# Moving the first value product behind a fourth group of factor products, and turning rows in two half buffers

## The chip, the cores and the metric

The kernel runs on one core of one Trainium2 chip. The metric is the device time of one execution in microseconds. All times below are microseconds unless marked ns. "Rows" are the 128 x 1024 slices of the first result on which everything behind works.

## The reference

```python
K = 2.0 * einsum('chn,hnl->chl', Cc, exp(dtA[:, :, None] * ell)).real      # (16, 128, 1024): first result h
h = K
y = layernorm(h)
h = h + attention(y, wq, wk, wv, wo)      # 32 heads of 32, causal, 16 batches of 128 rows
h = h + ffn_int8(layernorm(h), qweight_t, wscale, bias)
```

The first result is a sum of 64 damped waves per row. The kernel makes it as products of small factors (a fine table times a coarse one), normalises it and multiplies it by the value weights `wv` while later parts of it are still being made.

## The kernel before

The program has two blocks of engine queues, one after the other, with a barrier between them. This case is about the first block (to about 278) and the first 30 us of the second.

**Steps of the first block.** `for q in range(NCH)`, NCH = 16, stands in every engine's queue. In step q TensorE makes the factor products of group q (32 float32 matmuls, L791, `ps_k`), which ScalarE copies out in two evacuations (`evacuate`, L689, `kst`) and SP stores to `k_dram` (`group_stored`). VectorE makes the factors of group q ahead of that: five 128 x 1024 operations at L486, of which four read PSUM (`ps_t`) and one, the sum `wf<-wf`, reads SBUF twice. `ps_t` is filled by ScalarE (`copied(q)`), which needs the tables of the quarter that q is in: `first_angles`, `second_angles`, `block_angles`, then ScalarE's `sines`, then `step_tables` and `block_tables` on VectorE.

**Rows beside them.** With the groups of step n stored, `load_rows(n)` brings rows n back (into `kl` or `kl2`), `rows_statistics` (L201, L205) and GpSimd's `inverse_root` (L230) lead to `rows_normed` (L209), ScalarE and GpSimd split the result into a high and a low half-precision part in `xs` (`rows_high` L243, `rows_low` L248), and SP turns it by a DMA transpose into `xt` (`turn_rows`, L185) and stores it (`store_rows`). TensorE's `values(n)` multiplies `xt` by `wv`: for each half of the columns 24 matmuls of 512 columns (L268, `pj`), half 0 in full, then half 1. `values_high` (L254) and `values_low` (L261) take the two banks of `pj` out, and `values` of the next rows wait for that. `turn_rows(n)` waits until `values(n - 1)` has read the whole of `xt`.

**The order before.** In step q, from q = 3 on, TensorE runs `values(q - 3)` and then group q. VectorE runs in step q: `rows_statistics(q - 2)`, the factors with `rows_normed(q - 2)` in their midst, `values_low(q - 3, 0)`, a piece of tables where one is due, `values_low(q - 3, 1)`, and in steps 2, 7 and 11 `scale` of a weight matrix (L587 and five small operations behind it), for which ScalarE's `absolutes` and TensorE's `sums` (L773, in the midst of the group one step behind) must be done. From step 8 on ScalarE and GpSimd also split two weight tiles per step (`highs` L698/L700, `lows` L463) between `values_high(.., 0)` and `values_high(.., 1)`. So values 0 to 12 lie in the first block, 13 to 15 in the second.

**Second block.** It begins with `load_rows(15)`, rows 14 normed and turned into `ot`, values 13, 14 and 15, and goes on with queries, keys and attention of batch 0.

Of the kernel before, what the change touches and what calls it, by code (L numbers as in the profile page):

```python
# [14 lines left out]
P = 128  # L15
# [38 lines left out]
def vit_block(nc, x, log_dt, B, inv_A_real, A_imag, wq, wk, wv, wo, w8, wscale, bias, consts, out):  # L54
# [16 lines left out]
    with ExitStack() as ctx:  # L71
# [17 lines left out]
        def hs_(t, hf):  # L89
            return t[:, hf * HALF:(hf + 1) * HALF]  # L90
# [19 lines left out]
        xt = sb("xt", [P, 2, NA, P], F16)  # L110
# [13 lines left out]
        rows_loaded, x_rdy, x_high, x_low = sem("rows_loaded"), sem("x_rdy"), sem("x_high"), sem("x_low")  # L124
        rows_turned, x_stored = sems("rows_turned"), sem("x_stored")
        ones_set, v_full, v_high, v_low, v_stored = sem("ones_set"), sem("v_full"), sem("v_high"), sem("v_low"), sem("v_stored")
# [38 lines left out]
        def load_rows(sp, n, rows_):  # L165
# [8 lines left out]
            sp.dma_start(rows_, src[P * n:P * n + P]).then_inc(rows_loaded, 16)  # L174

        def turn_rows(sp, n, turned, halves):

            sp.wait_ge(x_low, n + 1)
            if n == 0:
                sp.wait_ge(abs_rdy, 2 * NA)  # L180
            elif n == LAST_ROWS:
                sp.wait_ge(v_full, 2 * (n - 1))
            elif n != NEXT_LAST:
                sp.wait_ge(v_full, 2 * n)
            sp.dma_start_transpose(turned.rearrange("p r k t -> p (r k) t"), halves).then_inc(rows_turned[n % 2], 16)  # L185
# [25 lines left out]
        def rows_statistics(dve, n, rows_):  # L211
            dve.wait_ge(rows_loaded, 16 * (n + 1))
            for hf in range(2):
                half_statistics(dve, n, 0, rows_, hf)
# [20 lines left out]
        def rows_high(act, n, rows_, halves):  # L235
# [4 lines left out]
            elif n != LAST_ROWS:  # L240
                act.wait_ge(x_stored, 16 * n)
                act.wait_ge(rows_turned[(n - 1) % 2], 16 * ((n - 1) // 2 + 1))
            act.activation(halves[:, 0:L], rows_, ACT.Copy).then_inc(x_high, 1)  # L243

        def rows_low(pool, n, rows_, halves):

            pool.wait_ge(x_high, n + 1)
            pool.tensor_tensor(halves[:, L:2 * L], rows_, halves[:, 0:L], ALU.subtract).then_inc(x_low, 1)  # L248
# [15 lines left out]
        def product(pe, m, hf, bank, high, low, full, ks=range(NA)):  # L264
# [4 lines left out]
            if NA - 1 in ks:  # L269
                last.then_inc(full, 1)  # L270

        def values(pe, n, turned, hf):

            pe.wait_ge(rows_turned[n % 2], 16 * (n // 2 + 1))
            if n == 0 and hf == 0:
                pe.wait_ge(tile_low, NA)
                pe.wait_ge(scale_rdy, 2)
            need(pe, v_low, 2 * (n - 1) + hf + 1)
            product(pe, V, hf, values_bank(n, hf), lambda k: turned[:, 0, k], lambda k: turned[:, 1, k], v_full)
# [3 lines left out]
        with ExitStack() as s12:  # L283
# [33 lines left out]
            out_stages = [kl[:], xs[:].rearrange("p r n -> p (r n)").bitcast(F32), xt[:].rearrange("p r k t -> p (r k t)").bitcast(F32),  # L317
# [42 lines left out]
            ABS_AT = {2: (16, 17), 3: (18, 19), 4: (20, 21), 5: (22, 23),  # L360
# [4 lines left out]
            SCALED_AT = {2: O, 7: K, 11: Q}  # L365
# [12 lines left out]
            def _(sp):  # L378
# [35 lines left out]
                for q in range(NCH):  # L414
                    if q >= 1:
                        load_rows(sp, q - 1, rows_of(q - 1))
                    if q >= 2:
                        turn_rows(sp, q - 2, xt[:], xs_rows)
                        store_rows(sp, q - 2, xs_rows)
                    group_stored(2 * q)  # L420
                    if q >= 3:
                        store_values(sp, q - 3)
                    group_stored(2 * q + 1)
                    if q >= 2 and q % 2 == 0 and q + 2 < NCH:
# [3 lines left out]
            def _(pool):  # L428
# [38 lines left out]
                for q in range(NCH):  # L467
                    if q >= 2:
                        inverse_root(pool, q - 2, 0)
                        rows_low(pool, q - 2, rows_of(q - 2), xs_rows)  # L470
# [3 lines left out]
            def _(dve):  # L474
# [140 lines left out]
                for q in range(NCH):  # L615
                    p, e, within = q // CP, q // 2, slice(q % 2 * HC, (q % 2 + 1) * HC)
                    if q >= 3:
                        rows_statistics(dve, q - 2, rows_of(q - 2))
# [1123 lines left out]
```

## Time and profile before

| | us |
|---|---|
| median of 3 runs | 981.36 (981.01 to 982.03) |
| the profiled execution, its own time | 984.21 |
| its span | 982.4 |
| TensorE busy | 883.7 (90% of the span) |
| VectorE, ScalarE, GpSimd busy | 731.1, 492.6, 478.7 |
| mean granted clock of TensorE | 0.967 of full speed |

An engine's busy share is a mean over stages; what a wait is worth has to be read from TensorE's order of time and from what ended each gap. A row of a timeline has start, duration, engine, line, operation, output and inputs, shape and count, and in brackets the idle time before it with what ended that.

### The profile page before, as it was taken

The numbers are of one execution on the slowest core, as the hardware profiler recorded it, in microseconds if no ns is written. First come the engines' busy times: TensorE is split into PE (matmuls) and PEld (weight loads), VectorE is DVE, ScalarE is ACT, GpSimd is POOL, SyncE is SP. The second block draws the span as 40 slices with busy tenths as digits, with TensorE's granted clock in tenths as the row PEclk, the third lists the DMA queues.
The fourth block names the chain that finished last, engine by engine and source line by source line (L and its number), as shares of the span: only waits on it lengthen the run. The fifth ranks groups of instructions, "written<-read, shape, count | busy, mean of one in ns | idle before, by whom it ended". The sixth has DMA issues, their size and how long they took to land.

```text
span 982.4 us, 18929 instructions
## 1 busy us (share of the span) xinstructions
PE 883.7 (90%) x6940; PEld 454.2 (46%) x6976; DVE 731.1 (74%) x1398; ACT 492.6 (50%) x1053; POOL 478.7 (49%) x531
## 2 busy tenths in 40 slices
PE   1638999999979996999999999999999999999864
PEld 0234555555544443454444444454445444544431
DVE  7998878986621566777787687777876877778675
ACT  6873435756521565555454555554554545545520
POOL 3172233657542444365464654654546546545541
PEclk9788999999999997999999999999999999999878
DMA  8926565575666777978988998788799878987952
GB/s 336 384 87 178 156 206 170 172 204 165 190 178 177 166 152 170 190 132 180 162 143 153 165 161 158 147 161 167 129 170 159 151 156 161 154 166 135 162 117 65
DMA packets 370459, 165.50 MB, mean 168 GB/s; under 512 B 324160, under 2 KB 352576, under 8 KB 370368
## 3 DMA queue, kind: packets, MB, share of 16 engines
q1 hardware_dynamic: 370368, 164.30, 75.8%
q8 instruction: 56, 0.92, 0.4%
q14 instruction: 35, 0.29, 0.1%
HBM read 50.87 MB, written 33.69 MB: 86 GB/s over the span
## 4 chain that ended last, share of the span: by engine, by line
PE 47%; DVE 10%; DMA 4%; POOL 3%; ACT 3%; issue 2%; SPq 2%; ACTq 0%; DVEq 0%
PE pj L268 37%; PE pj L1556 4%; DVE negmax L1230 2%; PE sc L1535 2%; DVE sc L1228 2%; DMA xt<-x_dram 1%; ACT pr L1414 1%; DMA xs<-x_dram 1%; PE ops L268 1%; PE ops L1545 1%; POOL wt L1084 1%; PE ops L1547 1%; PE ops L1546 1%; POOL qs L1084 1%; SPq L946 1%
## 5 line engine op out<-in xcount | busy, mean ns | idle before, releaser
L268 PE MATMUL pj<-wt,xt 128*128 128x512 f16 x1440 | 325.1, 382 | 22.9 <-DMA xt<-xs 18.6
L1084 POOL TENSOR_TENSOR wt<-pr,wt 128x512 f16<-128x512 f32 x128 | 152.5, 1192 | 212.3 <-ACT wt L1418 212.3
L1414 ACT ACTIVATE pr<-sc,negmax 128x128 f32<-128x128 f32 x512 | 145.8, 368 | 218.5 <-DVE negmax L1232 218.2
L268 PEld LDWEIGHTS pj<-wt,xt 128*128 128x128 f16 x1440 | 137.4, 98 | 186.2 <-DMA xt<-xs 21.2
L268 PE MATMUL pj<-wt,ot 128*128 128x512 f16 x768 | 177.0, 385 | 1.9 <-DMA ot<-xs 1.9
L268 PE MATMUL pj<-wt,xs 128*128 128x512 f16 x768 | 173.2, 379 | 2.7 <-DMA xs<-x_dram 1.6
L1084 POOL TENSOR_TENSOR qs<-qr,qs 128x512 f16<-128x512 f32 x64 | 88.5, 1382 | 74.5 <-ACT qs L1407 69.3
L268 PEld LDWEIGHTS pj<-wt,ot 128*128 128x128 f16 x768 | 73.4, 99 | 88.3 <-issue 5.2
L268 PEld LDWEIGHTS pj<-wt,xs 128*128 128x128 f16 x768 | 72.1, 97 | 85.5 <-issue 1.8
L1228 DVE TENSOR_TENSOR sc<-sc,cst 128x512 f32<-128x512 f32 x128 | 87.9, 687 | 6.3 <-PE sc L1535 5.8
L1230 DVE TENSOR_REDUCE negmax<-sc 128x4 f32<-128x512 f32 x128 | 88.5, 691 | 4.4
L1208 DVE SCALAR_TENSOR_TENSOR qr<-pj,coef,sinp 128x256 f32<-128x256 f32 x64 | 30.7, 480 | 76.5 <-ACT sinp L1395 40.8
L1418 ACT ACTIVATE wt<-pr 128x512 f16<-128x512 f32 x128 | 80.6, 630 | 4.0
L230 POOL TENSOR_TENSOR st<-st,cst 128x1 f32<-128x1 f32 x128 | 36.2, 283 | 80.8 <-DVE st L205 73.1
L463 POOL TENSOR_TENSOR wt<-wt 128x1024 f16<-128x1024 f32 x24 | 54.2, 2266 | 34.8 <-ACT wt L700 34.7
L1545 PE MATMUL ops<-vh,wt 128*128 128x33 f16 x512 | 52.3, 179 | 11.2 <-DVE o L1242 5.6
L1556 PE MATMUL pj<-wf,q8t 128*128 128x512 bf16 x213 | 52.6, 390 | 8.0 <-DMA q8t<-wt 6.2
L248 POOL TENSOR_TENSOR xs<-kl,xs 128x1024 f16<-128x1024 f32 x15 | 39.7, 2649 | 39.9 <-ACT xs L243 39.9
L791 PE MATMUL ps_k<-wf,fa 128*128 128x128 f32 x256 | 52.1, 287 | 5.8 <-DVE wt L486 5.8
L261 DVE SCALAR_TENSOR_TENSOR vl<-pj,vh 128x512 f16<-128x512 f32 x30 | 20.6, 687 | 49.0 <-ACT vh L254 48.8
L1545 PEld LDWEIGHTS ops<-vh,wt 128*128 128x128 f16 x512 | 43.2, 96 | 25.6 <-DMA wt<-wt 7.6
L791 PE MATMUL ps_k<-wf,wt 128*128 128x128 f32 x256 | 51.6, 285 | 0.0
(174 smaller groups left out, 1355.6 us busy)
## 6 DMA issues: line engine op xcount, KB each, us to landing
kl<-k_dram SPq DMA_DIRECT2D x22, 512.0 KB, 3.3
k_dram<-kst SPq DMA_DIRECT2D x32, 256.0 KB, 3.4
x_dram<-xs SPq DMA_DIRECT2D x15, 512.0 KB, 3.6
vh_dram<-vh SPq DMA_DIRECT2D x16, 264.0 KB, 3.6
vh<-vh_dram SPq DMA_DIRECT2D x32, 132.0 KB, 2.6
wt<-in_L_attn_wv SPq DMA_DIRECT2D x8, 512.0 KB, 8.3
wt<-in_L_attn_wk SPq DMA_DIRECT2D x8, 512.0 KB, 15.1
wt<-in_L_attn_wq SPq DMA_DIRECT2D x8, 512.0 KB, 10.4
```

Of the source, the lines that this page charges most:

```text
L230: pool.tensor_tensor(*step).then_inc(pch, 1)
L248: pool.tensor_tensor(halves[:, L:2 * L], rows_, halves[:, 0:L], ALU.subtract).then_inc(x_low, 1)
L268: last = pe.matmul(bank, a(k), wt[:, m, k, hf, part], start=(k, n) == (0, 0), stop=(k, n) == (NA - 1, 2))
L463: pool.tensor_tensor(dst[:, :, 1], staged(j).rearrange("p (f n) -> p f n", f=2), dst[:, :, 0], ALU.subtract).then_inc(tile_low, 1)
L791: last = pe.matmul(o, f[:, q % 2, h].rearrange("p c a -> p (c a)"), mags[:, q % 2, h].rearrange("p s t -> p (s t)"), start=f is fa, stop=f ...
L1084: pool.tensor_tensor(out_, full, high, ALU.subtract).then_inc(done, 1)
L1228: dve.tensor_tensor(s4, s4, mask.unsqueeze(1).to_broadcast([P, 4, P]), ALU.add).then_inc(masked, 1)
L1230: dve.tensor_reduce(negmax[:, w], s4, AX_X, ALU.max, negate=True).then_inc(max_found, 1)
L1414: last = act.activation(pr[:, g % 2, j], sc[:, w % 4, j], ACT.Exp, bias=negmax[:, w, j:j + 1])
L1418: act.activation(psp[:, g % 3, 0], pr[:, g % 2].rearrange("p j t -> p (j t)"), ACT.Copy).then_inc(ph_rdy, 1)
L1545: pe.matmul(oview[:, g % 2, at:at + HD + 1], pt[:, g % 3, 0, j], vh[:, h], start=True, stop=False)
L1556: last = pe.matmul(ffn_bank(b, hf), q8t[:, k], wf[:, k, hf * HALF:(hf + 1) * HALF], start=k == 0, stop=k == NA - 1)
```

## The change

TensorE gets four groups of factor products (0 to 3) ahead of the first value product, which moves from step 3 to step 4. With it every `values`, `rows_statistics`, `rows_normed`, `rows_high`, `rows_low` and `turn_rows` stands one step later, and values 12 stand behind the last group, at the end of the first block. Rows 0 are normed in step 3, the tables of the second quarter are finished in step 4 ahead of that step's factors, and the absolutes of `wk` and the scale of `wo` move by a step.

`xt` is split into two halves by columns, `[P, 2 (half), 2 (high, low), 4, P]`. Each half is turned by a DMA of its own with its own semaphore, and the first half may be overwritten when `values` of the rows before has done its first part (`v_half`). For that the product runs in parts: half the rows of `wv` for both banks of `pj`, then the other half. In the second block values 13 still wait for the second half of `xt`, which SP turns as its first act there, once values 12 are done.

```diff
+            if n == LAST_ROWS:
+                sp.wait_ge(v_full, 2 * (n - 1))
+                sp.dma_start_transpose(turned..., halves).then_inc(last_turned, 16)
+                return
+            for f in fs:
+                if 0 < n < NEXT_LAST:
+                    if f == 0:
+                        sp.wait_ge(v_half, n)
+                    else:
+                        sp.wait_ge(v_full, 2 * n)
+                sp.dma_start_transpose(turned[:, f]..., hs_(halves, f, L)).then_inc(rows_turned[f], 16)
...
+        def values_in_parts(pe, n, turned):
+            for part in range(2):
+                for hf in range(2):
+                    last = values(pe, n, turned, hf, range(4 * part, 4 * part + 4))
+                if part == 0:
+                    last.then_inc(v_half, 1)
...
-            ABS_AT = {2: (16, 17), 3: (18, 19), 4: (20, 21), 5: (22, 23),
+            ABS_AT = {3: (16, 17), 4: (18, 19), 5: (20, 21), 6: (22, 23),
-            SCALED_AT = {2: O, 7: K, 11: Q}
+            SCALED_AT = {3: O, 7: K, 11: Q}
... SyncE
+                    if q in (1, 2):
                         load_rows(sp, q - 1, rows_of(q - 1))
+                    if q >= 4:
+                        load_rows(sp, q - 2, rows_of(q - 2))
+                        turn_rows(sp, q - 3, xt[:], xs_rows, range(2) if q < NCH else range(1))
+                        store_rows(sp, q - 3, xs_rows)
+                    if q == NCH:
+                        break
                     group_stored(2 * q)
+                    if q >= 4:
+                        store_values(sp, q - 4)
                     group_stored(2 * q + 1)
+                    if q == 3:
+                        turn_rows(sp, 0, xt[:], xs_rows)
+                        store_rows(sp, 0, xs_rows)
... GpSimd
+                for q in range(NCH + 1):
+                    if q >= 3:
+                        inverse_root(pool, q - 3, 0)
+                        rows_low(pool, q - 3, rows_of(q - 3), xs_rows)
... VectorE (factors(q): as before, with rows_normed(q - 3) in it from q = 4)
+                    if q >= 4:
+                        rows_statistics(dve, q - 3, rows_of(q - 3))
+                    if q == 4:
                         step_tables(1)
                         block_tables(1)
+                    factors(q)
+                    if q >= 4:
+                        values_low(dve, q - 4, 0)
+                    if q == 3:
+                        rows_statistics(dve, 0, rows_of(0))
                         first_angles(1)
+                        rows_normed(dve, 0, rows_of(0))
                         second_angles(1)
                         block_angles(1)
...
+                    if q >= 4:
+                        values_low(dve, q - 4, 1)
+                rows_statistics(dve, NCH - 3, rows_of(NCH - 3))
+                rows_normed(dve, NCH - 3, rows_of(NCH - 3))
+                values_low(dve, NCH - 4, 0)
... ScalarE
+                    if q >= 4:
+                        rows_high(act, q - 3, rows_of(q - 3), xs_rows)
+                        values_high(act, q - 4, 0)
                         highs(tiles)
+                        values_high(act, q - 4, 1)
                     evacuate(2 * q)
                     if q == 3:
+                        rows_high(act, 0, rows_of(0), xs_rows)
                     evacuate(2 * q + 1)
+                    if q == 3:
                         sines(1)
+                        copied(4)
+                        copied(5)
... TensorE
+                    if q >= 4:
+                        values_in_parts(pe, q - 4, xt)
                     (group q)
+                values_in_parts(pe, NCH - 4, xt)
... SyncE, second block
+            turn_rows(sp, NCH - 3, xt[:], xs_rows, range(1, 2))
             load_rows(sp, LAST_ROWS, last_rows)
+            store_values(sp, NCH - 4)
```

## Rows read from the trace of the kernel before

**Rows 1.** Waits by engine and line, 40 to 345: us in total, times, longest.
```profile
PE pj L268 <- DMA xt<-xs: 18.6, 8, 14.0
...
PE ps_k L791 <- DVE wt L486: 5.8, 4, 3.6
```

**Rows 2.** Timeline of TensorE around the first value products.
```profile
77.22 12.93 PE L268 MATMUL pj<-wt,xt 128*128 128x512 f16 x48 [14.04 <-DMA xt<-xs]
...
94.66 10.53 PE L268 MATMUL pj<-wt,xt 128*128 128x512 f16 x48
...
105.03 0.38 PE L791 MATMUL ps_k<-wf,fa 128*128 128x128 f32 x2
...
109.65 1.68 PE L268 MATMUL pj<-wt,xt 128*128 128x512 f16 x7
```

**Rows 3.** Timeline of TensorE, steps 11 to 15 and second block.
```profile
211.01 0.49 PE L791 MATMUL ps_k<-wf,fa 128*128 128x128 f32 x2 [0.41 <-DVE wt L486]
...
216.21 1.04 PE L268 MATMUL pj<-wt,xt 128*128 128x512 f16 x4 [0.50 <-DMA xt<-xs]
...
261.12 10.53 PE L268 MATMUL pj<-wt,xt 128*128 128x512 f16 x48 [0.88 <-DMA xt<-xs]
...
278.50 10.52 PE L268 MATMUL pj<-wt,xt 128*128 128x512 f16 x48 [3.28 <-PEq L283]
...
290.89 10.53 PE L268 MATMUL pj<-wt,ot 128*128 128x512 f16 x48 [1.87 <-DMA ot<-xs]
```

**Rows 4.** Timeline of VectorE, 57 to 87 (steps 2 and 3).
```profile
57.58 1.48 DVE L486 TENSOR_TENSOR wt<-wk,cst 128x512 f32<-128x512 f32 x1
...
68.63 0.81 DVE L209 TENSOR_SCALAR kl<-kl,st 128x1024 f32<-128x1024 f32 x1 [0.90 <-POOL st L233]
...
70.48 0.68 DVE L587 TENSOR_REDUCE allmx<-pj 128x1 f32<-128x512 f32 x1
...
72.03 1.27 DVE L201 BATCH_NORM_STATS2 st<-kl 128x6 f32<-128x512 f32 x2
...
75.84 0.81 DVE L209 TENSOR_SCALAR kl<-kl,st 128x1024 f32<-128x1024 f32 x1
...
79.97 2.23 DVE L483 SCALAR_TENSOR_TENSOR qtab<-wt,stab 128x512 f32<-128x512 f32 x1
...
86.93 0.69 DVE L261 SCALAR_TENSOR_TENSOR vl<-pj,vh 128x512 f16<-128x512 f32 x1
```

**Rows 5.** Timeline of VectorE, angles of step 4, then steps 8 to 11.
```profile
101.28 0.68 DVE L486 TENSOR_TENSOR wt<-wk,cst 128x512 f32<-128x512 f32 x1
...
106.10 0.68 DVE L261 SCALAR_TENSOR_TENSOR vl<-pj,vh 128x512 f16<-128x512 f32 x1
...
154.70 1.21 DVE L486 TENSOR_TENSOR wf<-ps_t,qtab 128x1024 f32<-128x1024 f32 x1
...
161.20 0.68 DVE L261 SCALAR_TENSOR_TENSOR vl<-pj,vh 128x512 f16<-128x512 f32 x1
...
172.66 1.18 DVE L486 TENSOR_TENSOR wf<-ps_t,qtab 128x1024 f32<-128x1024 f32 x1
...
204.38 1.18 DVE L486 TENSOR_TENSOR wf<-ps_t,qtab 128x1024 f32<-128x1024 f32 x1
```

**Rows 6.** SyncE's queue: the first turn, the first block's last issue.
```profile
72.75 1.88 SPq L185 DMA_TRANSPOSE xt<-xs  x1
...
277.05 0.77 SPq L412 DMA_DIRECT2D k_dram<-kst  x1
```

**Rows 7.** DMA issues: kind, count, median us from issue to landing.
```profile
qt<-qs SPq DMA_TRANSPOSE x32, 3.2
...
kt<-qs SPq DMA_TRANSPOSE x32, 3.7
```

**Rows 8.** Windows: busy by engine, TensorE's granted clock (PEclk), DMA share.
```profile
57.70:62.00 4.30, 4.29 (x23) 4.29 (x24) 4.23 (x3) 4.06 (x4) 3.97 (x3) 0.60 0.63 179
...
77.00:82.00 5.00, 4.78 (x12) 1.71 (x13) 5.00 (x4) 1.06 (x1) 2.12 (x1) 0.50 0.84 256
```

More of the change, by code:

```diff
@@ L270, in product, with values @@
                 last.then_inc(full, 1)
-        def values(pe, n, turned, hf):
-            pe.wait_ge(rows_turned[n % 2], 16 * (n // 2 + 1))
-            if n == 0 and hf == 0:
+            return last
+        def values(pe, n, turned, hf, ks=range(NA)):
+            if n == LAST_ROWS:
+                pe.wait_ge(last_turned, 16)
+            else:
+                for f in sorted({k // 4 for k in ks}):
+                    pe.wait_ge(rows_turned[f], 16 * (n + 1))
+            if n == 0 and hf == 0 and 0 in ks:
                 pe.wait_ge(tile_low, NA)
                 pe.wait_ge(scale_rdy, 2)
-            need(pe, v_low, 2 * (n - 1) + hf + 1)
-            product(pe, V, hf, values_bank(n, hf), lambda k: turned[:, 0, k], lambda k: turned[:, 1, k], v_full)
+            if 0 in ks:
+                need(pe, v_low, 2 * (n - 1) + hf + 1)
+            return product(pe, V, hf, values_bank(n, hf), lambda k: turned[:, k // 4, 0, k % 4], lambda k: turned[:, k // 4, 1, k % 4], v_full, ks)
+        def values_in_parts(pe, n, turned):
[4 more added lines that the diff above has]
+                    last.then_inc(v_half, 1)
         xs_rows = xs[:].rearrange("p r n -> p (r n)")
@@ L613, in _, with factors @@
                 scale(V)
[L615 to L618, printed above, removed]
+                def factors(q):
+                    e, within = q // 2, slice(q % 2 * HC, (q % 2 + 1) * HC)
                     if q % 2 == 0:
@@ L779, in _ @@
                 for q in range(NCH):
-                    if q >= 3:
-                        for hf in range(2):
-                            values(pe, q - 3, xt, hf)
+                    if q >= 4:
+                        values_in_parts(pe, q - 4, xt)
                     pe.wait_ge(f1_rdy, 2 * (q + 1))
@@ L909, in normed_turned @@
                     sp.wait_ge(x_stored, 16 * NCH)
-                    sp.wait_ge(rows_turned[NEXT_LAST % 2], 16 * (NEXT_LAST // 2 + 1))
+                    for half in rows_turned:
+                        sp.wait_ge(half, 16 * (NEXT_LAST + 1))
                 elif b == 1:
@@ L1565, in _ @@
             for hf in range(2):
[L1566 removed]
+                values(pe, NEXT_LAST, ot, hf)
             first, second = range(4), range(4, NA)
```

88 lines of the change are left out of this document (35 added, 53 removed).

## The prediction

> **What bounds the kernel now.** I read the view by line, the waits of the first 345 us, then the timelines of TensorE, VectorE, GpSimd, ScalarE and SyncE's queue for the first block. Behind it the change alters only addresses (the order of the blocks in `xt` and `xs`), so what counts is when TensorE gets through value products 13 and 14; all behind hangs on that and is shifted with it.
>
> Of TensorE's waits before that point the largest is for turned rows, 18.6 us in 8 waits, one of them 14.0 [rows 1]: the first value product waits from the end of group 2 until `xt` lands at 77.22 [rows 2]. It then runs slowly: the next group starts 12.8 later, while product 1 takes 105.03 - 94.66 = 10.37 [rows 2]; the clock is 0.50 in that stretch, the lower of its two levels (1.2 and 2.4 GHz), after a long idle time [rows 8]. The seven other waits are below 0.9: 0.50 at 216.21, 0.88 at 261.12, and 0.86 for the two products between them [rows 3]. In the second block 3.28 go to the barrier and 1.87 to rows 14 [rows 3]. A step with `sums` (a group of 4.62 and a product of 10.37) takes 109.65 - 94.66 = 14.99 [rows 2].
>
> The second thing to see is VectorE. In steps 8 to 10 it hardly rests. The start of its factors goes from 154.70 to 172.66, 17.96 us, and then to 204.38 for two more steps, 31.72 [rows 5]. That is longer than TensorE's 14.99, and group 11 waits for its factors, 0.41 at 211.01 [rows 3]. The cause stands in the rows: an operation of 512 elements with two SBUF inputs takes 0.68 [rows 5] or, where GpSimd subtracts beside it, 2.23 [rows 4]. From step 8 on GpSimd has two weight tiles a step.
>
> **The change part by part.** The work of TensorE is the same; I compare instants with equal work done.
>
> *The start.* VectorE is free at 57.58 [rows 4]. Now the factors of group 3 come there. Factors with `rows_normed` take 161.20 - 154.70 = 6.5 [rows 5], without it (0.81 at 75.84 [rows 4]) 5.7; the sum of two SBUF tiles falls beside GpSimd's `lows` and I add 1.9 for it (2.23 against 0.68 is 1.6; a tile subtract in full would be about 2.2). So they end at 65.2, and group 3 runs in the gap. The statistics of rows 0 start there; from statistics to normed rows it was 75.84 - 72.03 = 3.8 [rows 4], which gives 69.0, against 68.63 before [rows 4]. The turn then goes out at 72.75 + 0.4 = 73.15 [rows 6]. Half a buffer is as large as the turns of queries and keys, 3.2 and 3.7 to landing [rows 7]; with 3.2 product 0 starts at 76.35, and, as slow as before, ends at 89.15. With it group 3 is done, which it was at 94.66 before [rows 2]: up to 5.5 gained.
>
> But group 4 needs factors, and step 4 has the tables of the second quarter ahead of them. From rows 0 normed (69.0): normed rows, block angles and scale, 72.03 - 68.63 = 3.4 [rows 4]; the second angles, 1.9 as my share of the 4.8 for all three sets [rows 5]; one operation blocked by GpSimd's subtract of rows 0, 2.0; statistics of rows 1, 1.4 (1.27 in the row at 72.03 [rows 4] and the aggregate). Then both tables, 86.93 - 79.97 = 7.0 less the 1.6 by which the first was blocked, so 5.4 [rows 4]; ScalarE's copy of as many elements, which I put at half of the 0.81 of a 1024-element operation [rows 4], 0.4; factors, 6.5. Together 69.0 + 3.4 + 1.9 + 2.0 + 1.4 + 5.4 + 0.4 + 6.5 = 90.0. So VectorE is last, by 0.9. The gain at this point is 94.66 - 90.0 = **4.7**; bounds 3.1 (one more blocked operation) and 5.5.
>
> *Steps 4 to 7.* Three steps of 14.99 from 90.0 bring the end of value product 3, in step 7, to 135.0. In step 5 the factors end at 90.0 and two `values_low` (0.6 each), 4.8 of angles, 1.4 and 6.5, so 103.9, and TensorE wants them at 105.0: no wait, slack 1.1. In steps 6 and 7 VectorE needs 6.5 + 1.4 + 1.2 and under 3.5 of tables, less than 14.99.
>
> *Steps 7 to 11.* `absolutes` of `wk` are a step later, so `scale(K)` in step 7 now waits for `sums` in the midst of group 7, which I put at 2.8 into that group (half of 4.62, and the sums). Then scale, 72.03 - 70.48 = 1.55 [rows 4], and statistics, 1.4: the factors of step 8 start at 140.8. The product in parts finishes bank 0 after 36 of 48 matmuls instead of 24, so `values_low(4, 0)` waits at the factors' end for another 0.6. With the old pitches [rows 5] the factors of step 11 start at 140.8 + 17.96 + 0.6 + 31.72 = 191.1 and group 11 at 197.6. Before, it started at 211.01 with one product more behind it [rows 3]: 211.01 - 10.37 - 197.6 = **3.0** gained. So 1.7 of the gain is given back, as TensorE, whose DMA waits in those steps are gone, now waits for VectorE (about 2.7 in all: four groups and four products from 135.0 would end at 195.0). It waits in two places: `values_low(.., 1)`, behind the tables, holds up the second bank of the next product, and factors hold up groups 9 to 11. If VectorE's pitch could shrink this would vanish; if the later `values_low(.., 0)` pushes one more operation of angles or tables under GpSimd's subtracts, it costs about 2.1 each time.
>
> *Steps 11 to 15.* No tables; VectorE has slack, and ScalarE, which takes bank 1 only after its `highs`, delays `values_low(.., 1)` into that slack. The first half turned during the product removes the waits 0.50, 0.86, 0.86 and 0.88 [rows 3]: **3.1**. The two issues of a turn cost SyncE no more than the one, and what stands behind them there (store of rows, store of the group, store of values) waited for the same product before. Half turns that collide with these stores could land at 4 or 5 us instead of 3.2; the second half has 3.7 for the group and 5.2 for the first part as cover, so I cost that at nothing.
>
> *The barrier.* Before, the block ended with SyncE's issue at 277.05 + 0.77 = 277.82 [rows 6] and TensorE started 0.7 later; the two idle times are 3.28 + 1.87 = 5.15 [rows 3]. Now the last to reach the barrier is TensorE with product 12, started right behind group 15 with its rows turned. Behind it come 0.7 for the barrier, and SyncE issues the second half of rows 13, which nothing covers: 3.2, up to 3.7 [rows 7]. That is an idle time of 3.9 (to 4.4). Rows 14 are loaded earlier than before and normed during product 13, so the 1.87 vanishes: gain **1.2**. Rows 15, the store of them and `x` of batch 0 lose the cover of that 1.87; I take no wait there, and at worst 1.9.
>
> By the Trainium skill (DMA: Bandwidth & Descriptors, Anatomy of one DMA) a transfer costs about 2.0 us fixed and its bytes at 436 GB/s, which for the 256 KB of a half is an estimate of 2.6 us, 0.6 less than the row. The idle time would then be 3.3 and the whole gain 0.6 larger. That fit is for DMAs from GpSimd's queue, and the turns of this trace took longer, so I keep the row.
>
> *Sum.* 4.7 - 1.7 + 3.1 + 1.2 = 7.3. The profiled execution of before took 984.21; with 7.3 off, 976.9. It stands 2.85 above the median of the runs, 981.36, so the forecast is **974.1**.
>
> **Rivals.**
> *VectorE does not hold TensorE up in steps 8 to 11* (A2). Its operations drift against GpSimd's as they are free to, and some of the blocking goes. For it: the block is by chance of timing. Against it: 17.96 and 31.72 with no rest between [rows 5]. Gain 7.3 + 2.7 = 10.0: 971.4.
> *The clock or the start is dearer* (A3). TensorE fell to a granted clock of 0.60 after an idle time in step 2 and 0.50 after the long one [rows 8]; it did not after the 3.28 at the barrier, since product 13 took 10.52 [rows 3]. Now that idle time is 3.9. If the clock falls there, product 13 loses 12.8 - 10.4 = 2.4: gain 4.9, 976.5.
> The Trainium skill (TensorE: Matmul & The Clock Gate, What's actually happening) has the gate look at the recent activity of the engine on a raster of its own, so that the same idle time may or may not bring the lower level; by it this rival could come in some executions and not in others.
> *Nothing is left* (A4). Group 4 starts at 91.6 or later, steps 8 to 10 take one blocked operation more in two of them (4.2), and the cover of rows 15 is missed: gain under 2, 980.
> *Slower* (A5), one mechanism: the later `values_low(.., 0)` puts more of VectorE's two-input operations of angles and tables under GpSimd's subtracts. Each costs about 2.1 in steps in which VectorE has no slack. It decides from the fifth on, 7.3 + 2.0 = 9.3 against 5 x 2.1 = 10.5: 984.6. Against it: VectorE's operation gets its turn after each subtract, and GpSimd has three a step, so this asks for nearly two more in each of steps 8 to 10.
>
> **How the numbers follow.** The main case has 0.52 (its own range 972.3 to 976.0), A2 0.17, A3 0.14, A4 0.10, A5 0.07. Faster by over 0.2% (under 979.4; 0.2% is about what a measurement of this kernel can tell from no change) are the first three and a little of A4: 0.84; within 0.2% 0.10, slower 0.06. The range from 970.8 to 978.8 holds the main case, nearly all of A2 and A3, and leaves out the rest.
>
> **What the profile after would show.** TensorE: group 3 near 65, an idle time of 7 to 9 before product 0, product 0 at 76.3 and slow, group 4 at 90.0 with a short wait for VectorE; no wait for `xt` in steps 5 to 15; waits for `vl` and for factors in steps 8 to 11, some 2.7 in sum; group 11 at 197.6; product 13 after 3.9 idle near 269.5; product 14 with no wait. VectorE busy without rest from 57 to 90, and the pitch of its factors in steps 8 to 11 at 18.6 and 15.9. The forecast is wrong in its first term if group 4 starts before 89 or after 92, in its second if group 11 doesn't wait for VectorE, in its last if rows 13 land late or product 14 or the first queries wait.

## The result and the profile after

The changed kernel took 975.93 us (median of 5, 973.67 to 977.71) where the kernel before took 981.03 (5 runs, 980.88 to 982.03): a ratio of 0.9941, 95% interval 0.9926 to 0.9957. Timed again beside the kernel before it gave 975.44 (6 runs) against 982.46 (11 runs), 0.9934 (0.9912 to 0.9957). The medians put it 5.1 and 7.0 us below the kernel before, and both intervals leave out 1; the forecast was 974.1. The profiled execution took 977.71, its span 975.7, against 984.21 and 982.4.

TensorE's timeline of the first block shows where that comes from. Lines have moved: L282 is the value product, L834 the group, L520 an operation of VectorE on two tensors, L275 `values_low`, which writes `vl`.

```profile
63.13 0.79 PE L834 MATMUL ps_k<-wf,fa 128*128 128x128 f32 x2 [3.77 <-DVE wt L520]
...
76.55 13.30 PE L282 MATMUL pj<-wt,xt 128*128 128x512 f16 x48 [7.03 <-DMA xt<-xs]
89.95 0.49 PE L834 MATMUL ps_k<-wf,fa 128*128 128x128 f32 x2
...
94.49 10.52 PE L282 MATMUL pj<-wt,xt 128*128 128x512 f16 x48
...
153.65 2.75 PE L282 MATMUL pj<-wt,xt 128*128 128x512 f16 x12
157.41 7.93 PE L282 MATMUL pj<-wt,xt 128*128 128x512 f16 x36 [1.01 <-DVE vl L275]
...
172.76 7.93 PE L282 MATMUL pj<-wt,xt 128*128 128x512 f16 x36 [0.21 <-DVE vl L275]
...
188.93 7.93 PE L282 MATMUL pj<-wt,xt 128*128 128x512 f16 x36 [1.02 <-DVE vl L275]
196.78 0.49 PE L834 MATMUL ps_k<-wf,fa 128*128 128x128 f32 x2
201.31 10.52 PE L282 MATMUL pj<-wt,xt 128*128 128x512 f16 x48
211.67 0.38 PE L834 MATMUL ps_k<-wf,fa 128*128 128x128 f32 x2
...
271.17 13.26 PE L282 MATMUL pj<-wt,xt 128*128 128x512 f16 x48 [3.62 <-DMA xt<-xs]
284.27 10.52 PE L282 MATMUL pj<-wt,ot 128*128 128x512 f16 x48
```

Group 3 stands in the old gap of 14.04 [rows 2], and group 4 follows product 0 at 89.95. Products 5, 6 and 7 (the split rows at 153.65, 169.80 and 185.15) stop in their midst for a `pj` bank that VectorE, still at the end of its steps 8, 9 and 10, has not yet taken out. From group 11 on no idle time is shown until the barrier. There, product 13 is idle for 3.62 and then takes 13.10 instead of 10.36; product 14 no longer waits.

The waits between 40 and 345 (us in total, times, longest) are to be read beside [rows 1]:

```profile
PE pj L282 <- DMA xt<-xs: 10.6, 2, 7.0
...
PE ps_k L834 <- DVE wt L520: 7.9, 3, 3.8
...
PE pj L282 <- DVE vl L275: 2.2, 3, 1.0
```

Eight waits for turned rows have become two, and one kind is new, the 2.2 for `vl`. Windows around products 0 and 13 (length, busy time of PE, PEld, DVE, ACT and POOL with the number of instructions, then the granted clock, the DMA share and GB/s):

```profile
76.50:82.00 5.50, 5.45 (x13) 1.94 (x14) 5.29 (x13) 0.00 (x0) 3.29 (x7) 0.50 0.69 215
267.90:271.00 3.10, 0.00 (x0) 0.00 (x0) 2.66 (x9) 0.60 (x1) 1.13 (x4) 0.82 0.89 215
271.20:275.00 3.80, 3.80 (x10) 1.33 (x11) 1.94 (x3) 1.06 (x1) 1.55 (x4) 0.50 0.80 267
275.00:284.00 9.00, 9.00 (x39) 3.95 (x38) 1.77 (x4) 0.60 (x1) 2.67 (x8) 0.90 0.50 117
```

After the idle time at the barrier the clock is at its lower level: 10 matmuls in 3.80, where about 17 fit at full clock (48 take 10.36). The chain that ended last names what the idle time is made of:

```profile
268.02 3.06 DMA xt<-xs
271.08 0.09 issue
271.17 23.62 PE pj L282 x96
```

The second half of rows 13 is on its way for 3.06 with nothing beside it on TensorE.

From the start of product 14 to the end of the span it is 691.5 before (982.4 - 290.89) and 691.4 after (975.7 - 284.27). The change acts ahead of that instant, so the instants below carry the account. Over all twelve profiles that remainder lies between 689.9 and 691.7, a scatter of 1.8, of which 1.3 stands between two executions of the changed kernel alone.

### The profile page after: what moved, and what is told of

Read it like the earlier page. It is cut to its first block, busy times and chain, and to the rows that moved or that the text cites. A ratio compares the mean times of both kernels' runs of the same rounds, so it can differ in the third digit from the quotient of the medians.

```text
span 975.7 us, 18995 instructions
## 1 busy us (share of the span) xinstructions
PE 889.5 (91%) x6976; PEld 456.4 (47%) x6976; DVE 726.2 (74%) x1398; ACT 492.7 (51%) x1053; POOL 485.1 (50%) x531
## 4 chain that ended last, share of the span: by engine, by line
PE 50%; DVE 9%; DMA 4%; ACT 3%; POOL 3%; issue 2%; SPq 1%; ACTq 0%; DVEq 0%
PE pj L282 40%; PE pj L1605 4%; PE sc L1584 2%; DVE negmax L1277 2%; DVE sc L1275 1%; DMA xt<-x_dram 1%; ACT pr L1462 1%; PE ops L282 1%; PE ops L1594 1%; POOL wt L1131 1%; PE ops L1596 1%; PE ops L1595 1%; DMA xs<-x_dram 1%; POOL qs L1131 1%; DVE quant L1236 1%
## 5 line engine op out<-in xcount | busy, mean ns | idle before, releaser
L282 PE MATMUL pj<-wt,xt 128*128 128x512 f16 x1440 | 328.1, 384 | 14.2 <-DMA xt<-xs 10.6
L282 PEld LDWEIGHTS pj<-wt,xt 128*128 128x128 f16 x1440 | 139.0, 99 | 178.1 <-issue 18.1
L282 PE MATMUL pj<-wt,xs 128*128 128x512 f16 x768 | 174.9, 381 | 3.3 <-DVE qr L1257 2.0
L282 PE MATMUL pj<-wt,ot 128*128 128x512 f16 x768 | 175.7, 383 | 0.1
L282 PEld LDWEIGHTS pj<-wt,xs 128*128 128x128 f16 x768 | 72.6, 98 | 87.4 <-issue 3.6
L282 PEld LDWEIGHTS pj<-wt,ot 128*128 128x128 f16 x768 | 73.1, 98 | 85.4 <-issue 3.5
L1605 PE MATMUL pj<-wf,q8t 128*128 128x512 bf16 x240 | 58.4, 389 | 6.2 <-DMA q8t<-wt 6.2
L262 POOL TENSOR_TENSOR xs<-kl,xs 128x1024 f16<-128x1024 f32 x15 | 43.6, 2905 | 34.6 <-ACT xs L257 34.6
L834 PE MATMUL ps_k<-wf,fa 128*128 128x128 f32 x256 | 53.2, 291 | 8.0 <-DVE wt L520 7.9
L275 DVE SCALAR_TENSOR_TENSOR vl<-pj,vh 128x512 f16<-128x512 f32 x30 | 20.6, 687 | 48.8 <-ACT vh L268 48.6
L834 PE MATMUL ps_k<-wf,wt 128*128 128x128 f32 x256 | 52.2, 287 | 0.0
```

The costliest lines, as they stand in the source:

```text
L262: pool.tensor_tensor(both(halves, 1), split(rows_), both(halves, 0), ALU.subtract).then_inc(x_low, 1)
L282: last = pe.matmul(bank, a(k), wt[:, m, k, hf, part], start=(k, n) == (0, 0), stop=(k, n) == (NA - 1, 2))
L834: last = pe.matmul(o, f[:, q % 2, h].rearrange("p c a -> p (c a)"), mags[:, q % 2, h].rearrange("p s t -> p (s t)"), start=f is fa, stop=f ...
L1605: last = pe.matmul(ffn_bank(b, hf), q8t[:, k], wf[:, k, hf * HALF:(hf + 1) * HALF], start=k == 0, stop=k == NA - 1)
```

## The experiments

All were timed beside the kernel before, in three comparisons: the first holds the changed kernel again, the 13 matmuls, product 13 in parts and the tables (kernel before 982.46); the second the absolutes, the late half turns, the order with half turns and the best version (981.67); the third the order with a whole turn and the halves alone (982.02). Across comparisons the ratios are to be compared, not the medians. In each, what is not in the diff is the changed kernel, and the result is computed in full.

| kernel | median us (range) | ratio to before (95%) | product 14 starts |
|---|---|---|---|
| before | 982.46 (11 runs), 981.67 (12), 982.02 (17) | | 290.89 |
| changed, again | 975.44 (973.33 to 977.89) | 0.9934 (0.9912 to 0.9957) | 283.23 |
| 13 matmuls ahead of product 13 | 971.63 (969.78 to 974.51) | 0.9896 (0.9874 to 0.9919) | 281.60 |
| product 13 in parts | 974.07 (972.98 to 978.03) | 0.9926 (0.9902 to 0.9949) | 280.94 |
| tables a step earlier | 973.81 (971.77 to 975.20) | 0.9917 (0.9894 to 0.9941) | 281.06 |
| absolutes of `wk` a step earlier | 974.64 (974.11 to 979.25) | 0.9937 (0.9916 to 0.9957) | 283.43 |
| both half turns late | 976.48 (974.22 to 979.55) | 0.9949 (0.9931 to 0.9967) | 283.21 |
| order alone, two half turns | 985.15 (984.68 to 986.73) | 1.0039 (1.0026 to 1.0053) | 292.96 |
| order alone, one whole turn | 983.22 (980.18 to 984.61) | 1.0006 (0.9994 to 1.0018) | 290.02 |
| halves alone, old order | 977.86 (976.98 to 978.65) | 0.9957 (0.9943 to 0.9972) | 284.66 |
| best version | 970.25 (969.47 to 970.68) | 0.9883 (0.9867 to 0.9899) | 277.16 |

**The changed kernel again.**

> The changed kernel itself, once more beside the kernels it is compared with here. Theory: the clock gate decides at the barrier. In the first profile product 13 began after an idle time of 3.6 us and took 13.1 instead of 10.4, and the five runs lie 4 us apart, where those of the kernel before lie 1.2 apart. If the gate falls in some executions and not in others, the runs here again spread over about 3 to 4 us, with a median near 976. Rival: the spread comes from elsewhere (a DMA, the chip) and will not be tied to product 13.

The first block repeats: product 0 at 76.54, group 4 at 89.95, product 13 at 271.18 after 3.65 idle. Product 13 took 12.05 this time, 1.7 over 10.36 instead of 2.7. The single runs spread over 4 to 5 us, and the kernel before over 6 in the same comparison, so the spread need not come from product 13. Between the two profiles of the changed kernel 1.05 of the difference lies in product 13 and 1.3 behind the start of product 14 (691.4 against 690.2 to the end).

**Is it the clock at the barrier?** Product 13 kept whole, with 13 matmuls of nobody's use ahead of it, whose inputs are there already:

```diff
+            for n in range(13):
+                pe.matmul(ops[:, 1].rearrange("p k t -> p (k t)"), wt[:, V, 0, 0, 0, 0:P], wt[:, V, 0, 1, 0], start=True, stop=True)
```

> Thirteen matmuls of 512 columns whose result nobody uses stand at the head of TensorE's second block, 2.8 us of work in the 3.6 us in which it waits for the second half of rows 13. Theory of the clock: product 13 starts at the same time as in the changed kernel but takes 10.4 instead of 13.1, so the time falls by up to 2.7 us where the clock fell, about 1.5 in the median, and the runs lie closer together. Rival (product 13 was slow for another reason than the clock, or the gate falls anyhow): no difference, or 0 to 0.5 us slower where the extra matmuls overrun the wait.

TensorE's timeline and the windows of this kernel (columns as above):

```profile
268.05 2.96 PE L1612 MATMUL ops<-wt 128*128 128x512 f16 x13 [0.45 <-PEq L311]
271.24 10.52 PE L282 MATMUL pj<-wt,xt 128*128 128x512 f16 x48 [0.23 <-issue]
281.60 10.52 PE L282 MATMUL pj<-wt,ot 128*128 128x512 f16 x48
```

```profile
267.90:271.00 3.10, 2.95 (x13) 1.20 (x13) 2.65 (x9) 0.60 (x1) 1.11 (x4) 1.00 0.90 218
271.20:281.60 10.40, 10.36 (x49) 4.73 (x49) 3.81 (x6) 1.66 (x2) 4.27 (x11) 1.00 0.73 201
```

Product 13 starts at the same time and is done in 10.36 at a granted clock of 1.00, beside the same work of the other engines. So it is shown that the late transfer costs more than its 3 us, because the clock falls behind it: 2.74 in the profile of after, 1.69 in that of the second run. The median is 3.8 lower, where I expected about 1.5; the intervals overlap, and the profiles don't explain the rest.

**Product 13 in parts**, so that its first part uses the half turned long before:

```diff
-            for hf in range(2):
-                values(pe, NCH - 3, xt, hf)
+            for part in range(2):
+                for hf in range(2):
+                    values(pe, NCH - 3, xt, hf, range(4 * part, 4 * part + 4))
```

> Value product 13, the first of the second block, runs in parts like those before it, so that only its first half has to be there when it starts; the second half lands beside it. Theory (the uncovered half turn and the clock behind it cost the change most of what it leaves lying): product 13 starts under 1 us after product 12 instead of 3.6, saves 2.7 to 3.0 of idle time, and keeps the full clock, which saves another 2.7 where it fell: 3 us below the changed kernel at least and 5.7 at most, so 970 to 973, and a smaller spread. Rival (what follows the barrier is set by rows 14 or 15, not by TensorE): product 14 or the first queries wait instead, and less than 1.5 us is left.

```profile
268.17 10.53 PE L282 MATMUL pj<-wt,xt 128*128 128x512 f16 x48 [0.70 <-DMA xt<-xs]
280.94 10.52 PE L282 MATMUL pj<-wt,ot 128*128 128x512 f16 x48 [2.24 <-issue]
```

The second half lands under the first part. Product 13 starts 3.0 earlier and is 2.74 shorter than in the profile of after, but product 14 starts only 3.33 earlier; the rest, 2.4, is in a wait ahead of it: rows 14 are now late, as they were before the change (1.87 in [rows 3]). The idle time and the slow product of after had covered that. The median is 1.4 below that of the changed kernel, outside the 970 to 973 that I expected and with intervals that overlap; the rival of the expectation is what came.

Rows 14 also are turned in two halves now, while product 14 runs whole and needs both at its start. Here the turn goes out at 275.95 and product 14 starts 4.99 later; the whole turn before took 4.52 (286.37 to 290.89). The first half takes 3.2 to land, so with product 14 in parts too it could have started up to 1.8 earlier, an estimate (275.95 + 3.2 against 280.94) that no run tests.

**Does VectorE hold TensorE up in steps 8 to 10?** Angles and tables of the last quarter one step earlier (steps 7, 8 and 9 instead of 8, 9 and 10):

```diff
-                        if q % CP == 0:
-                            first_angles(p + 1)
...
+                    if q in (4, 7):
+                        first_angles(q // 3 + 1)
...
+                    if q in (5, 8):
+                        step_tables(q // 3 + 1)
+                    if q in (6, 9):
+                        block_tables(q // 3)
...
-                    if q % CP == 0 and 0 < q // CP < PARTS - 1:
-                        sines(q // CP + 1)
+                    if q in (4, 7):
+                        sines(q // 3 + 1)
```

> The last set of tables is made one step earlier: its angles (and their sines) in step 7, where GpSimd has no weight tiles, step tables in step 8, block tables in step 9; nothing in step 10. Theory (VectorE is the bound in steps 8 to 10, since its operations with two SBUF inputs wait behind GpSimd's subtracts): the three waits of TensorE for values_low there, 1.01, 0.21 and 1.02 in the profile, and the 0.1 at each factor group vanish but for some tenths: 2.0 us less, group 11 near 194.8 instead of 196.8. Rival (those waits only stand in for another one, of ScalarE or of a turn): the same 2 us come back as other waits in the same steps and nothing is gained.

VectorE's timeline in after, from the angles of step 8 to the last of the factors of group 11:

```profile
148.07 0.68 DVE L520 TENSOR_TENSOR wt<-wk,cst 128x512 f32<-128x512 f32 x1
...
149.86 2.37 DVE L520 TENSOR_TENSOR wt<-wk,cst 128x256 f32<-128x256 f32 x1
152.26 2.10 DVE L531 TENSOR_SCALAR wt<-wt,cst 128x256 f32<-128x256 f32 x1
...
158.62 1.18 DVE L520 TENSOR_TENSOR wf<-ps_t,qtab 128x1024 f32<-128x1024 f32 x1
...
166.66 2.51 DVE L520 TENSOR_TENSOR stab<-wt,stab 128x512 f32<-128x512 f32 x1
169.09 2.35 DVE L520 TENSOR_TENSOR tabs<-wt,tabs 128x256 f32<-128x256 f32 x1
...
181.74 2.25 DVE L520 TENSOR_TENSOR wt<-wt,tabs 128x256 f32<-128x256 f32 x1
184.02 2.23 DVE L520 TENSOR_TENSOR tabs<-wt,wk 128x256 f32<-128x256 f32 x1
...
186.51 0.41 DVE L520 TENSOR_TENSOR tabs<-wt,wk 128x256 f32<-128x256 f32 x1
...
195.50 1.22 DVE L520 TENSOR_TENSOR wt<-ps_t,xq 128x1024 f32<-128x1024 f32 x1
```

An operation of 256 columns that takes 0.41 takes 2.2 to 2.4 where GpSimd subtracts beside it. An operation on one tensor and a constant is held up too: the row at 152.26 takes 2.10, where one of the same kind and size takes 0.35 at 154.74. With the tables a step earlier, in VectorE's and TensorE's timelines of that kernel:

```profile
134.98 0.42 DVE L520 TENSOR_TENSOR wt<-wk,cst 128x256 f32<-128x256 f32 x1
```

```profile
153.56 10.52 PE L282 MATMUL pj<-wt,xt 128*128 128x512 f16 x48
...
171.98 7.93 PE L282 MATMUL pj<-wt,xt 128*128 128x512 f16 x36 [0.87 <-DVE vl L275]
...
199.15 10.52 PE L282 MATMUL pj<-wt,xt 128*128 128x512 f16 x48
```

The angles now lie in a step in which GpSimd has no weight tiles, and the operation takes 0.42. Two of three waits for `vl` are gone, and product 8, the row at 199.15, starts 2.16 earlier than its 201.31 in after. It is shown that VectorE held TensorE up there. The median is 1.6 below that of the changed kernel, with intervals that overlap.

**Absolutes and sums of `wk` one step earlier**, so that the scale of `wk` in step 7 no longer waits for the midst of group 7:

```diff
-            ABS_AT = {3: (16, 17), 4: (18, 19), 5: (20, 21), 6: (22, 23),
+            ABS_AT = {2: (16, 17), 3: (18, 19), 4: (20, 21), 5: (22, 23),
-                            pe.wait_ge(scale_rdy, n // NA)
+                            pe.wait_ge(scale_rdy, 1 if n == 2 * NA else n // NA)
```

> The absolutes and sums of the key weights move back one step (from steps 3 to 6 to steps 2 to 5), as in the kernel before, so that scale(K) in step 7 finds them done and no longer waits for the midst of group 7 (1.32 us idle in VectorE in the profile of the change, 137.28). Theory (VectorE is the bound from step 7 to 11): the factors of step 8 start at 138.9 instead of 140.28, and as there is no rest up to group 11 nearly all of it arrives there: group 11 at about 195.5 instead of 196.8, 1.2 us less; TensorE's three waits for values_low in steps 8 to 10 fall from 2.2 in sum to about 1. Rival (TensorE's own order sets the pace and these waits are not additive): group 11 stays within 0.3 us of 196.8.

```profile
138.02 10.52 PE L282 MATMUL pj<-wt,xt 128*128 128x512 f16 x48
...
156.57 7.93 PE L282 MATMUL pj<-wt,xt 128*128 128x512 f16 x36 [1.01 <-DVE vl L275]
```

My reason was wrong, though TensorE gained 0.8. The waits for `vl` are the same three (1.01, 0.20 and 1.02); the gain is there already at the product at 138.02 (138.86 in after), ahead of the dense steps. It comes from the sums: a group with them takes 4.43, one without 3.57, and one set now lies in group 3, in front of an idle time. In step 8 VectorE, free earlier, waits 1.17 for ScalarE, which takes out TensorE's bank. In the measured time no gain is shown: the ratio is 0.9937, that of the changed kernel 0.9934.

**Both half turns late**, behind the whole product, products still in parts:

```diff
-                        sp.wait_ge(v_half, n)
+                        if n == NCH - 3:
+                            sp.wait_ge(v_half, n)
+                        else:
+                            sp.wait_ge(v_full, 2 * n)
```

> Both halves of the rows are turned only when the whole product of the rows before is done (except rows 13, as in the change); the product still runs in parts. It separates the split from the early turn. Theory: half a turn lands in 3.2 us and the group of factor products covers 3.57 (steps 12 to 15) or 4.43, and the second half has another 5.2 of cover, so a product waits under 0.3 us each time: under 1.5 us is lost in all. Rival (turning the first half while TensorE still reads the second is what removes the waits): each product of steps 12 to 15 waits 0.5 to 0.9 us as before, 3 us lost.

Between products 0 and 13 the profile has no wait for `xt`, and product 13 starts at 271.17, as in after. The ratio is 0.9949 for 0.9934, with intervals that overlap, so no loss is shown either. So the early start of the first turn isn't what removes the waits. A whole turn needed 4.3 from issue to landing and has a group of 3.57 as cover; a half needed 3.2. The DMA issues of after, then those of the kernel with the order alone and whole turns:

```profile
xt<-xs SPq DMA_TRANSPOSE x28, 3.2
```

```profile
xt<-xs SPq DMA_TRANSPOSE x14, 4.3
```

A product in parts needs only the first half at its start; the run after this one has two half turns and whole products, and there the waits are back.

**The order alone.** First with products whole but two half transposes, both needed at the start:

```diff
-                    if f == 0:
-                        sp.wait_ge(v_half, n)
-                    else:
-                        sp.wait_ge(v_full, 2 * n)
+                    sp.wait_ge(v_full, 2 * n)
...
-            turn_rows(sp, NCH - 3, xt[:], xs_rows, range(1, 2))
+            turn_rows(sp, NCH - 3, xt[:], xs_rows, range(2))
```

> The new order without the half buffers' gain: products run whole (bank 0 in full, then bank 1), both half turns go out when the product of the rows before is done, and both are needed at its start; rows 13 are turned in full in the second block. Theory: the start keeps its 4.7 us (group 4 near 90), steps 12 to 15 get their waits of 0.7 to 1.0 each back (3.4), a few tenths in the other steps, and at the barrier the idle time is 0.7 and 1.25 and 3.2, so 5.1 instead of 3.6, with the lower clock behind it. So 4 to 5.5 us slower than the change, about 980, 1 to 2 us below the kernel before. Rival (the order alone brings the whole gain, the halves are ornament): within 1 us of the change.

This came out slower than I expected: every product from 1 to 12 waits, 7.9 in sum, up to 1.19. The profile names no releaser for these waits, but each product starts 4.5 to 4.9 behind the first of its two issues, where one whole turn lands in 4.3: two issues in a row bring the second half in later than one issue the whole. So it was no clean test of the order, and I ran it again with the old single transpose:

```diff
-                sp.dma_start_transpose(turned[:, f].rearrange("p r k t -> p (r k) t"), hs_(halves, f, L)).then_inc(rows_turned[f], 16)
+                sp.dma_start_transpose(turned.rearrange("p f r k t -> p (f r k) t"), halves).then_inc(rows_turned[0], 16)
```

> The new order of steps alone: products whole, each of rows turned by one whole transpose as before the change, rows 13 turned whole as the first act of the second block. Theory (the order only pays together with the half buffers): group 4 starts near 90.5 to 91 (the whole turn lands about 1 later than a half, and VectorE is last in any case), the waits for turned rows of 0.3 to 1 per step are back (3 to 5 in sum), and product 13 has a whole turn of 4.3 and the barrier uncovered, about 5, and runs at the lower clock (12.9). Product 14 starts at 288 to 291 against 290.9 before: 979 to 982, the same as before. In the earlier run of the order alone, with two half transposes at the end of each product, the median was 985; the difference to this run is then the price of the second transpose, 2 to 4 us. Rival: the order carries most of the gain by itself (4 or more): 977 or less. Second rival: the order itself costs 2 as in that run: 983 or more.

```profile
77.65 13.25 PE L279 MATMUL pj<-wt,xt 128*128 128x512 f16 x48 [10.30 <-DMA xt<-xs]
90.74 0.38 PE L828 MATMUL ps_k<-wf,fa 128*128 128x128 f32 x2
...
171.51 10.53 PE L279 MATMUL pj<-wt,xt 128*128 128x512 f16 x48 [0.48 <-DMA xt<-xs]
...
278.22 11.96 PE L279 MATMUL pj<-wt,xt 128*128 128x512 f16 x48 [4.80 <-DMA xt<-xs]
290.02 10.52 PE L279 MATMUL pj<-wt,ot 128*128 128x512 f16 x48
```

The order by itself wins 3.9 at group 4 and has 0.9 left at product 14; the ratio, 1.0006, shows no change. (The median of 983.22 stands above the 979 to 982 that I expected; the kernel before beside it had 982.02.) The two ratios differ by 0.33%, 3.2 us, the price of the second transpose in this place; in the profiles product 14 differs by 2.9.

**The halves alone**, in the order of before (step numbers and the places of `rows_normed`, `scale` and the tables back to those of before; the cut shows SyncE's queue only):

```diff
-                for q in range(NCH + 1):
-                    if q >= 4:
-                        load_rows(sp, q - 2, rows_of(q - 2))
-                        turn_rows(sp, q - 3, xt[:], xs_rows, range(2) if q < NCH else range(1))
+                for q in range(NCH):
+                    if q >= 2:
+                        turn_rows(sp, q - 2, xt[:], xs_rows)
```

> The half buffers alone: the order of steps before the change, rows turned in two halves, products 0 to 12 in parts. Theory: the start gains about 1 (a half lands 1 earlier after the idle time of 14), the waits for turned rows in steps 12 to 15 (3.1 in sum before) go, product 13 still waits about 3.3 behind the barrier and rows 14 still keep product 14 waiting for about 2. VectorE is late in steps 8 to 11 and takes part of the first us back. Product 14 starts at 286.5 to 288 against 290.9: 976.5 to 979. Rival: the halves bring nothing in the old order, because VectorE sets the time up to step 11 and the start is bound as before: product 14 at 290 or later, 981. With the run of the order alone this says whether the two parts add up or need each other.

```profile
76.22 12.02 PE L282 MATMUL pj<-wt,xt 128*128 128x512 f16 x48 [13.00 <-DMA xt<-xs]
...
92.50 10.52 PE L282 MATMUL pj<-wt,xt 128*128 128x512 f16 x48
...
213.46 10.52 PE L282 MATMUL pj<-wt,xt 128*128 128x512 f16 x48
...
271.84 10.52 PE L282 MATMUL pj<-wt,xt 128*128 128x512 f16 x48 [2.50 <-PEq L311]
284.66 10.52 PE L282 MATMUL pj<-wt,ot 128*128 128x512 f16 x48 [2.29 <-issue]
```

Instants with the same work done, from these profiles:

| | before | halves alone | order alone (whole turns) | both (the change) |
|---|---|---|---|---|
| groups 0 to 3, product 0 | 94.66 | 92.50 | 90.74 | 89.95 |
| groups 0 to 11, products 0 to 8 | 215.71 | 213.46 | 213.36 | 211.67 |
| product 13 starts | 278.50 | 271.84 | 278.22 | 271.17 |
| product 14 starts | 290.89 | 284.66 | 290.02 | 284.27 |

(215.71 is 216.21 less its wait of 0.50 [rows 3].) In the profile the halves alone give 6.2 of the 6.6, more than I expected (product 14 at 284.66, not 286.5 to 288). Up to 0.9 of that may be chance: product 0 took 11.85 to the start of the next group where before it took 12.77, since the clock rose sooner, and in the old order that goes through to product 1. The order leads by 2.55 after product 0 and by 1.8 at group 12, but it leaves half a turn uncovered at the barrier (3.62 idle for 2.50) and with it loses the clock for product 13. The ratios leave it about 2 (0.9957 against 0.9934 and 0.9941), but the intervals overlap: that the new order adds to the halves is not shown. What is shown is that the order alone gives no change of the measured time and the halves alone most of the gain.

**The best version** joins product 13 in parts, the earlier tables, the earlier absolutes, and statistics and inverse root of rows 14 in the first block:

```diff
+                rows_statistics(dve, NEXT_LAST, kl[:])
+                inverse_root(pool, NEXT_LAST, 0)
```

> All that the experiments point to: value product 13 in parts, the last tables one step earlier, the absolutes of the key weights one step earlier, and the statistics and inverse root of rows 14 made at the end of the first block, so that rows 14 are normed as soon as the second block starts and product 14 waits 0.6 us instead of the 2.24 that it waited with product 13 in parts alone. Theory (the terms add, since each frees another wait): group 11 near 194.5 (2.3 less than the change), product 13 3.0 earlier behind the barrier and at full speed, product 14 starting 6.5 to 7.5 us before that of the change, so at about 277, and a median of 968 to 970. Rival (the terms share one wait): product 14 not before 280, median above 972.

```profile
266.05 10.52 PE L282 MATMUL pj<-wt,xt 128*128 128x512 f16 x48 [0.60 <-DMA xt<-xs]
277.16 10.52 PE L282 MATMUL pj<-wt,ot 128*128 128x512 f16 x48 [0.59 <-issue]
```

970.25, 1.17% below before and faster than both kernels, at the edge of the 968 to 970 I expected: product 13 runs at full clock, and the wait for rows 14 that product 13 in parts had laid bare is down from 2.24 to 0.59.

## Why the prediction was right, and where it was not

The forecast of 974.1 is 1.8 below the measured 975.93, and the range holds it. Step by step, at equal work in the profiles (the gain at product 14 is 6.62, the sum of the four lines):

| term | predicted | measured |
|---|---|---|
| start, to group 4 | +4.7 | +4.71 (94.66 to 89.95) |
| middle, to group 11 | -1.7 | -0.85 (3.86 left: 211.01 - 10.37 - 196.78) |
| steps 11 to 15 | +3.1 | +3.81 (7.67 at the end of group 15 and product 12) |
| barrier, to product 14 | +1.2 | -1.05 |

**The start is right, and for its reason.** Forecast was VectorE at 90.0. In all eight profiles of the new order with half turns and products in parts, product 0 took from 11.8 to 13.3, and group 4 started between 89.86 and 90.04, with a wait for its factors where product 0 was quick: 1.59 in the kernel with 13 matmuls added. The product isn't last there, VectorE is. Group 3 started at 63.13 and not near 65, since VectorE began its factors at 56.04, not 57.58, and the blocked sum cost 1.3 and not 1.9; product 0 started at 76.55 for 76.3.

**The middle was right in kind, mis-sized, and shows elsewhere.** The term of 1.7 came out as 0.85. VectorE's factors have a pitch of 18.34, 15.35 and 16.16 in after, where I had 18.6 and 15.9, which is 0.4. Another 0.5 lies ahead of them: the factors of step 8 start at 140.28 and not 140.8, as a step with sums took 14.79 and not the 14.99 that I carried over from before. My test for this step was that group 11 waits for its factors. The profile shows it no idle time, but it starts at 196.78, 0.06 behind the end of its last factor operation (195.50 + 1.22). The shown waits are in the midst of products, at `vl`, 2.24 in sum. Such waits stand in all eight kernels with products in parts, the one in the old order too, and in none of the three with whole products: a product in parts needs its second bank after 12 matmuls, not after 24. By an estimate from the rows, a whole product 5 would have found that bank free at 158.8 (153.65 + 5.2), ended at 164.0, and left group 9 waiting for its factors until 165.2. So the parts move VectorE's lateness from the groups into the products and don't make it. Rival A2, no hold-up at all, falls with the tables' experiment.

**Steps 11 to 15: the right waits, read too small.** I added the four idle times to 3.1. The pitch of a step says more: (261.12 - 216.21) / 3 = 14.97 before [rows 3], 13.93 after (201.31 to 215.24), 1.04 a step for a shown wait of about 0.87. An idle time counts from the modelled end of a matmul, which lies 0.17 behind the instant at which a ready one would have started; four steps make the missing 0.7. The reason that I gave was only half of it: the late turns did as well.

**The barrier failed.** I kept a full clock for product 13, since it had lasted through 3.28 idle [rows 3], and gave the fall a chance of 0.14 (A3). The idle time was 3.62, not 3.9, and the wait for rows 14 did go, but the lower clock took 2.74: +1.2 became -1.05. Rival A3 came true with its place and nearly its price (2.4), and its 976.5 is nearer to the measured 975.93 than the forecast is. The total came out near the forecast partly by luck: the two terms before it had been put too low by 0.85 and 0.71, which left 6.62 gained for 7.3. The other 1.1 of the 1.8 lies in the reference: the profiled execution of after stands 1.78 above its median, that of before 2.85 above the one I used. And the instant near 269.5 at which I saw product 13 start does not follow from my own terms: they give 278.50 - 3.0 - 3.1 + 0.6 = 273.0, and it was 271.17.

The Trainium skill (TensorE: Matmul & The Clock Gate, What's actually happening) has the level follow the engine's recent activity on a raster of its own; I took from it that the fall would come in some executions and not in others. In the profiles here it came behind every idle time of 3.6 or more at this place (seven, one execution each), and behind none of 3.28, 2.50 or less (one each of 3.28, 2.50, 0.70 and 0.60). What the executions without a profile did there is not known. What varied was its price: 1.7 or 2.7 behind 3.6, 1.4 behind 4.80 and 2.4 behind 5.02.

The Trainium skill (DMA: Bandwidth & Descriptors, Anatomy of one DMA) gave 2.6 for a half turn, an estimate from its fit. The trace does not agree: 3.06 behind the barrier and 3.2 in the median, so keeping the row was right.

A4 and A5 did not come: group 4 was on time, and VectorE had six operations of over 2 in steps 8 to 10, two a step, as many as before. What stays open is whether the changed kernel is faster than the halves alone at all: the ratios put it about 2 us below with intervals that overlap, the two profiles 0.4 and 1.4 below at product 14.

## What to carry to other kernels

Ask of a buffer split what its consumer needs first: here the waits went because a product could start on half of its rows, not because that half was sent sooner, and two halves that are needed at once came later than one whole. A transfer left uncovered in front of TensorE costs its own time and then the clock of the work behind it, so what is moved to a barrier needs a part that can run at once. Once that hole is closed, look for the next input that it had covered, and take tables and other work of VectorE on SBUF operands out of the steps in which GpSimd is busy.

## What the runs showed of the hardware

- The granted clock was at its lower level behind each of the five idle times of 3.62 to 3.68 at the barrier (0.50 in after, from 271.20 to 275.00), with 1.7 or 2.7 lost over the next product, and product 13 kept its 10.4 behind 3.28, 2.50 and 0.7. Thirteen matmuls without use, 2.96 in the idle time, let product 13 start at the same time (271.24 for 271.17) and saved that loss.
- A transpose of half the buffer took 3.2 from issue to landing, of the whole 4.3; an issue of a half held SyncE for 1.24 to 1.26 where it stood alone, of the whole for 1.74 to 2.05. Two halves in a row at the end of a product, both needed at once, made the kernel 3.2 us slower than one whole turn did.
- A VectorE operation with two SBUF inputs took 2.2 to 2.5 beside GpSimd's subtract whether it had 256 columns (0.41 alone) or 512 (0.68), and one on one tensor and a constant 2.10 (0.35 alone). The price was nearly the same for each operation, so the small ones suffered most. Operations of factors that read PSUM took 1.2 throughout.
